# Tanh units of two, four and five pieces over two turns of a shared ring, in place of units of one size

## The chip, the cores and the metric

The kernel runs on one core of one Trainium2 chip. The metric is the device time of one execution in microseconds (us); the time given for a kernel is the median of its runs.

## What is computed

A gated cross-attention block and a quantised gated feed-forward block on `x` of 2 x 2048 x 512, in f32. The first block compares every one of the 4096 rows with each of 77 text rows by an additive score:

```python
h = jnp.tanh(txt_proj[:, None, :, :] + feat_proj[:, :, None, :] + b[None, None, :, :][..., 0, :])
rho = jnp.einsum('bftd,d->bft', h, w[:, 0])
rho = rho + (1.0 - qm)[:, None, :] * NEG
att = jax.nn.softmax(rho, axis=-1)
txt_h = jnp.einsum('bft,btd->bfd', att, textual_features)
```

`h` has 2 x 2048 x 77 x 512 elements, and each needs one add, one tanh and one multiply-add into a score. The feed-forward block behind it (1408 wide, with fake quantisation over whole tensors) is not touched by the change.

## The kernel before

The 512 channels lie on the 128 partitions in EC = 4 parts (e). A **piece** p is one e and one text row t: `feat` of that e, a few hundred to 2048 columns long (one column for each row of x), plus one column of `atxt` as a scalar for each partition. Pieces come in three stages of STAGE = 4 * 77 = 308: in the first a piece has 2048 columns (all rows of batch 0), in the second 1536 (most rows of batch 1), in the third 512 (the rest of batch 1).

Three engines pass a piece on through `ring`, a buffer of 18432 columns (9 pieces of the first stage, 12 of the second, 36 of the third):

- VectorE writes the sum of piece p into its place in the ring (`add_text`, L764, one instruction for each piece) and counts up `sums_ready`. Before it writes, it waits until the piece that stood there has been scored (`free_at`, semaphore `scored`).
- ScalarE takes a **unit** of several neighbouring pieces, waits for the sum of the last of them, and runs tanh over the unit in place in one instruction (L549), which counts up `tanh_done`.
- TensorE waits at the first piece of a unit for its tanh, and then scores piece after piece (`score`, L1167 in the first two stages, L1172 in the third), each counting up `scored`. In the first two stages four (three) groups of 32 output columns work side by side on one piece, in the third on four pieces.

`UNITS` is the list of (first piece, number of pieces, width), `place(p)` the columns of a piece. Here each unit has one of NSLOT = 3 slots of 6144 columns: 3 pieces of the first stage, 4 of the second, 12 of the third.

All three engines run one instruction stream each, in the order of the program. Between the adds VectorE has much other work at fixed piece numbers: quantising the weights of the feed-forward block in 15 jobs of four steps over four pieces (`QUANT_AT`: L839, L843, L845, L850, L856), their copies (`WCOPY_AT`), copies of projections (`FEAT_COPY_AT`, L646), statistics, row maxima and norms of the rows of x, and the softmax of the stages that are done (L780 to L806). TensorE has projections (`FEAT_AT`, L1105, one step at every second piece for part of each 77), transposes, and 30 short matmuls ahead of the third unit from the end (`keep_warm(30, 0)`). The first 9 pieces (EARLY) are made in another way. Behind the last score a chain of small steps leads into the feed-forward block.

Of the kernel before, what the change touches and what calls it, by code (L numbers as in the profile page):

```python
# [5 lines left out]
def flamingo_gated_block(nc, x, ctx_in, q_mask, g_xattn, g_ffn, Ws, W, w, b, Wcw, bcw, Wcb, bcb,  # L6
# [31 lines left out]
    STAGE = EC * T  # L38
    PIECES = 3 * STAGE
    PER_B, LAST = STAGE, 2 * STAGE  # L40
    WIDTH = (S, S - 512, 512)
    SLOT, NSLOT = 3 * S, 3
    UNITS = []
    for stage, sizes in enumerate(([3] * (STAGE // 3) + [STAGE % 3], [4] * (STAGE // 4), [12] * (STAGE // 12) + [4] * 2)):
        for n in sizes:
            UNITS.append((sum(u[1] for u in UNITS), n, WIDTH[stage]))
    assert sum(u[1] for u in UNITS) == PIECES
    UNIT_OF = [u for u, (_, n, _) in enumerate(UNITS) for _ in range(n)]
    EARLY, FIRST = 9, 6
    KG = -(-T // 32)  # L50
# [10 lines left out]
    with stack:  # L61
# [9 lines left out]
        R0 = NSLOT * SLOT  # L71
        ring = big[:, 0:R0]
# [196 lines left out]


        def place(p):
            first, n, width = UNITS[UNIT_OF[p]]
            col = UNIT_OF[p] % NSLOT * SLOT + (p - first) * width
            return slice(col, col + width)

        def free_at(p):
            u = UNIT_OF[p]
            if u < NSLOT:
                return 0
            first, _, width = UNITS[u]  # L280
            before, n, old = UNITS[u - NSLOT]
            return before + min(n, -(-(p + 1 - first) * width // old))

        MAX0_AT = {12 + 4 * i: i for i in range(BT)}
        TEXT_AT = {8 + 8 * (e - 1): e for e in range(1, EC)}
# [25 lines left out]
        def feats_before(p):  # L311
            if p >= LAST:
                return len(FEATS)
            return sum(bt * EC + e < p // T + 1 for bt, e, part, _, _ in FEATS[:-2])
# [165 lines left out]
        def _(act):  # L480
# [58 lines left out]
            def exp_scores(bt, c):  # L539
                act.wait_ge(shifted, Q4 * bt + c + 1)  # L540
                es = e_sb[:, c, 0:ROWQ[bt] * KG * 32]
                nc.scalar.activation(es, es, ACT.Exp).then_inc(exp_done, 1)

            for u in range(UNIT_OF[EARLY], len(UNITS)):
                first, n, width = UNITS[u]
                at = u % NSLOT * SLOT
                unit = ring[:, at:at + n * width]
                act.wait_ge(sums_ready, first + n - EARLY)
                nc.scalar.activation(unit, unit, ACT.Tanh).then_inc(tanh_done, 1)  # L549
                if u in EXP_AFTER:  # L550
                    exp_scores(*EXP_AFTER[u])
# [83 lines left out]
        def _(dve):  # L635
# [117 lines left out]
            def add_text(p):  # L753
                e, t = p // T % EC, p % T
                if p < PER_B:
                    src, bt = feat[:, e % 2, :], 0
                elif p < LAST:
                    src, bt = feat[:, e % 2, 0:S - 512], 1
                else:
                    home, col = LAST_FEAT[e]  # L760
                    src, bt = feat[:, home, col:col + 512], 1
                if free_at(p):
                    dve.wait_ge(scored, free_at(p))
                v.tensor_scalar(ring[:, place(p)], src, atxt[:, e, bt * T + t:bt * T + t + 1], None,  # L764
                                ALU.add).then_inc(sums_ready, 1)
# [320 lines left out]
        def _(pe):  # L1086
# [69 lines left out]
            def score(p):  # L1156

                e, t = p // T % EC, p % T
                unit = ring[:, place(p)]
                if p < EARLY:  # L1160
                    pe.wait_ge(early_done, p + 1)
                elif p == UNITS[UNIT_OF[p]][0]:
                    pe.wait_ge(tanh_done, UNIT_OF[p] + 1 - UNIT_OF[EARLY])
                if p < LAST:
                    k, g = t // 32, t % 32
                    for part in range(Q4 if p < PER_B else Q4 - 1):
                        last = mm(bank(k)[32 * part:32 * part + 32, :], wslide[:, e, 31 - g:63 - g],  # L1167
                                  unit[:, part * 512:(part + 1) * 512], start=(e == 0 and g == 0), stop=True,
                                  skip_group_check=True)
                else:  # L1170
                    j, g = t % JT, t // JT
                    last = mm(bank(LB)[32 * j:32 * j + 32, :], wslide[:, e, 31 - g:63 - g], unit,  # L1172
                              start=(e == 0 and g == 0), stop=True, skip_group_check=True)
                last.then_inc(scored, 1)
# [201 lines left out]
```

## Time and profile before

| | us |
|---|---|
| median of 3 runs (lowest to highest) | 1362.23 (1361.23 to 1362.76) |
| the profiled execution | 1363.06 |
| its span | 1360.9 |
| ScalarE busy in the span | 1244.6 (91%) |
| VectorE busy | 1171.8 (86%) |
| TensorE busy | 1115.1 (82%) |
| first tanh unit starts | 49.07 |
| last score done, about | 1109.2 |

The profile is of one execution. A row of a group gives the engine, the line, what it writes and reads, how often, the busy time and the mean of one, and the idle time of the engine just before it with what ended it. A row of the timeline gives the start, the length from the start of the first to the end of the last of the merged instructions, and in brackets the idle time before the first. An instruction's duration holds a part that overlaps the next one, so the distance between two starts is shorter than a duration.

### The profile page before, as it was taken

Reading aid. Unit: us, or ns where it says so; the run is one execution under the profiler, and the core shown is the slowest. Engines: PE = TensorE matmul, PEld = TensorE weight load, DVE = VectorE, ACT = ScalarE, POOL = GpSimd, SP = SyncE. Lnnn points to the kernel's source line nnn. Section 1 sums busy time; section 2 is a strip of 40 time slices with the busy share of each in tenths; the row PEclk is TensorE's granted clock in tenths of the full one; section 3 lists DMA queues with packets and bytes.
Section 4 is the critical chain, followed back from the end, with each engine's and each line's share of the span. In section 5 each row is a group of like instructions: output and inputs, shape, how many; then the busy total and the mean of one; then the engine's idle time right before and its main releaser. Section 6 shows DMA issues by size and latency. Waiting matters only on the chain.

```text
span 1360.9 us, 17126 instructions
## 1 busy us (share of the span) xinstructions
PE 1115.1 (82%) x7046; PEld 356.6 (26%) x7046; DVE 1171.8 (86%) x1689; ACT 1244.6 (91%) x454; POOL 14.0 (1%) x32
## 2 busy tenths in 40 slices
PE   7897678788776787789798798697676689999999
PEld 5321111111221121122122122121111145444444
DVE  7988999988999999788989888777899968888777
ACT  5999999999999999999999999999999966555695
POOL 4000000000000000000000000000000000000000
PEclk9999899899889999899999999999989899999999
DMA  7000011100111001000000100000000005733197
GB/s 226 1 16 10 23 54 55 54 9 8 39 39 39 17 16 37 1 0 1 1 22 22 45 1 1 0 0 0 1 1 0 1 2 136 226 79 85 55 344 243
DMA packets 45250, 65.13 MB, mean 48 GB/s; under 512 B 19019, under 2 KB 21339, under 8 KB 45173
## 3 DMA queue, kind: packets, MB, share of 16 engines
q1 hardware_dynamic: 44272, 63.72, 14.8%
q8 instruction: 55, 0.90, 0.3%
q10 hardware_dynamic: 197, 0.32, 0.1%
q14 instruction: 22, 0.18, 0.0%
q0 software_dynamic: 704, 0.01, 0.0%
HBM read 46.20 MB, written 14.16 MB: 44 GB/s over the span
## 4 chain that ended last, share of the span: by engine, by line
ACT 74%; PE 17%; DVE 6%; DMA 1%; issue 1%; SPq 0%; DVEq 0%
ACT big L549 73%; PE ps L1308 10%; PE ps L1345 5%; DVE big L764 3%; DMA wgu<-in_x_dram 1%; DMA aux<-aux 1%; PE ps L1172 0%; PE ps L1283 0%; DVE bn L682 0%; ACT big L504 0%; SPq L350 0%; DVE block_sums L806 0%; DVE aux L800 0%; ACT big L533 0%; DVE wgu L690 0%
## 5 line engine op out<-in xcount | busy, mean ns | idle before, releaser
L549 ACT ACTIVATE big<-big 128x6144 f32<-128x6144 f32 x204 | 1056.5, 5268 | 0.4 <-DVE big L764 0.4
L764 DVE TENSOR_SCALAR big<-big,atxt 128x1536 f32<-128x1536 f32 (+2 forms) x915 | 795.4, 922 | 120.4 <-PE ps L1167 115.7
L1167 PE MATMUL ps<-big,wslide 128*32 128x512 f32 x4312 | 607.2, 620 | 186.6 <-ACT big L549 184.5
L1167 PEld LDWEIGHTS ps<-big,wslide 128*32 128x32 f32 x4312 | 132.0, 111 | 603.7 <-ACT big L549 311.9
L1308 PE MATMUL ps<-aux,wgu 128*128 128x512 bf16 x672 | 145.4, 379 | 0.9 <-DMA aux<-aux 0.9
L1105 PE MATMUL ps<-big,aux 128*128 128x512 f32 x256 | 140.6, 639 | 1.5 <-ACT big L490 1.2
L595 ACT ACTIVATE aux<-ps,sgux 128x512 f32<-128x512 f32 x87 | 59.7, 687 | 68.9 <-PE ps L1308 65.1
L1172 PE MATMUL ps<-big,wslide 128*32 128x512 f32 x616 | 88.1, 685 | 41.3 <-ACT big L549 41.3
L1308 PEld LDWEIGHTS ps<-aux,wgu 128*128 128x128 bf16 x672 | 65.6, 98 | 80.2 <-DMA aux<-aux 1.4
L1022 DVE SCALAR_TENSOR_TENSOR big<-ps,sgux,aux 128x512 f32<-128x512 f32 x87 | 65.3, 750 | 18.4 <-PE ps L1308 14.1
L1345 PE MATMUL ps<-wd,wgu 128*128 128x512 bf16 x341 | 73.8, 379 | 0.3 <-DVE wgu L1054 0.3
L1105 PEld LDWEIGHTS ps<-big,aux 128*128 128x128 f32 x256 | 39.1, 188 | 100.1 <-issue 98.3
L1025 DVE TENSOR_REDUCE hm<-big 128x1 f32<-128x512 f32 x87 | 59.7, 686 | 3.0
L613 ACT ACTIVATE big<-big,gmax 128x1408 int16<-128x1408 f32 (+2 forms) x33 | 46.3, 1418 | 3.2 <-DVE gmax L984 3.2
L1172 PEld LDWEIGHTS ps<-big,wslide 128*32 128x32 f32 x616 | 19.8, 119 | 105.7 <-ACT big L549 63.7
L1345 PEld LDWEIGHTS ps<-wd,wgu 128*128 128x128 bf16 x341 | 33.3, 98 | 40.4 <-issue 0.4
L1069 DVE TENSOR_TENSOR aux<-ps,aux 128x512 f32<-128x512 f32 x31 | 21.1, 682 | 12.2 <-DMA out_dram<-aux 9.5
L622 ACT ACTIVATE aux<-aux,resB,resA 128x512 f32<-128x512 f32 x32 | 25.7, 803 | 3.6 <-DVE aux L1072 2.9
L569 ACT ACTIVATE aux<-aux,ab 128x512 int16<-128x512 f32 x32 | 25.6, 803 | 3.7 <-DVE ab L991 3.7
L1118 PE MATMUL ps<-identb 128*128 128x128 bf16 x348 | 22.9, 229 | 0.3 <-DVE cols L700 0.3
L1054 DVE TENSOR_SCALAR wgu<-big 128x1408 bf16<-128x1408 int16 (+2 forms) x33 | 17.9, 542 | 5.8 <-ACT big L613 5.5
L1118 PEld LDWEIGHTS ps<-identb 128*128 128x128 bf16 x348 | 22.1, 104 | 2.4 <-issue 2.0
(174 smaller groups left out, 419.8 us busy)
## 6 DMA issues: line engine op xcount, KB each, us to landing
aux<-in_x_dram SPq DMA_DIRECT2D x96, 256.0 KB, 2.8
out_dram<-aux SPq DMA_DIRECT2D x31, 256.0 KB, 3.7
hidden_spill<-big SPq DMA_DIRECT2D x6, 768.0 KB, 4.4
big<-hidden_spill SPq DMA_DIRECT2D x6, 768.0 KB, 7.3
wgu<-in_x_dram SPq DMA_DIRECT2D x11, 256.0 KB, 7.5
aux<-in_L_ffn_w_gate_dram SPq DMA_DIRECT2D x11, 256.0 KB, 2.6
aux<-in_L_ffn_w_up_dram SPq DMA_DIRECT2D x11, 256.0 KB, 2.9
aux<-in_L_ffn_w_down_dram SPq DMA_DIRECT2D x4, 704.0 KB, 4.0
```

The lines of the kernel that those rows point to most:

```text
L549: nc.scalar.activation(unit, unit, ACT.Tanh).then_inc(tanh_done, 1)
L595: nc.scalar.activation(sg[:, m % 2, :], bank(m % 3), ACT.Silu, scale=sgux[:, i, 0:1])\
L613: nc.scalar.activation(h_int[:, slot2[q], c0:c1, j, 0:P], part, ACT.Copy, scale=gmax[:, 3:4])\
L764: v.tensor_scalar(ring[:, place(p)], src, atxt[:, e, bt * T + t:bt * T + t + 1], None, ALU.add).then_inc(sums_ready, 1)
L1022: v.scalar_tensor_tensor(h_slots[:, rb % SLOTS, i, :], bank(3 + m % 3), sgux[:, i, 1:2], sg[:, m % 2, :], ALU.mult, ALU.mult).then_inc(h_r ...
L1025: v.tensor_reduce(hm[:, m:m + 1], h_slots[:, rb % SLOTS, i, :], AX, ALU.max, apply_absolute_value=True).then_inc(dve_step, 1)
L1105: last = mm(bank(FB[n % 2]), w_sb[:, k, e * P:(e + 1) * P], xnT[:, k, part * 512:(part + 1) * 512], start=(k == 0), stop=(k == EC - 1), sk ...
L1118: mm(bank(to)[:, 0:P], identb[:, :], identb[:, :], start=True, stop=True)
L1167: last = mm(bank(k)[32 * part:32 * part + 32, :], wslide[:, e, 31 - g:63 - g], unit[:, part * 512:(part + 1) * 512], start=(e == 0 and g = ...
L1172: last = mm(bank(LB)[32 * j:32 * j + 32, :], wslide[:, e, 31 - g:63 - g], unit, start=(e == 0 and g == 0), stop=True, skip_group_check=True)
L1308: last = mm(bank(3 * g + m % 3), wgu8[:, 2 * k + g, i * P:(i + 1) * P], xqT[:, rb % 2, k, :], start=(k == 0), stop=(k == EC - 1))
L1345: last = mm(bank(n % 6), hq[:, q % 2, i, j * P:(j + 1) * P], wd[:, i, :], start=(i == 0), stop=(i == IC - 1))
```

## The change

Units no longer have slots. A piece's place follows from its number alone, round the ring of its stage (`FROM` is where a stage begins in the ring), and a unit may have any size, as long as it lies in one stretch or is cut in two equal halves at the end of the ring; then one instruction takes both halves through an access pattern of two segments. In the first stage two turns of the ring (18 pieces) make units of 4, 4, 2, 4, 4 pieces, where they made six of 3. In the second (24 pieces, 12 in a turn) 5, 5, 4, 5, 5 in place of six of 4, and in the third (72 pieces) 15, 15, 12, 15, 15 in place of six of 12.

```diff
+    RINGS = tuple(NSLOT * SLOT // width for width in WIDTH)
+    FROM = [0]
+    for s in range(2):
+        end = (FROM[s] + STAGE - 1) % RINGS[s] + 1
+        FROM.append(-(-end * WIDTH[s] // WIDTH[s + 1]) % RINGS[s + 1])
+    SIZES = ([3] * 3 + [4, 4, 2, 4, 4] * 16 + [4, 4, 2, 1],
+             [5, 4] + [5, 5, 4, 5, 5] * 12 + [5, 5, 1],
+             [3] + [15, 15, 12, 15, 15] * 4 + [9, 4, 4])
     UNITS = []
-    for stage, sizes in enumerate(([3] * (STAGE // 3) + [STAGE % 3], [4] * (STAGE // 4), [12] * (STAGE // 12) + [4] * 2)):
+    for stage, sizes in enumerate(SIZES):
...
         def place(p):
-            first, n, width = UNITS[UNIT_OF[p]]
-            col = UNIT_OF[p] % NSLOT * SLOT + (p - first) * width
-            return slice(col, col + width)
+            stage = p // STAGE
+            col = (FROM[stage] + p - stage * STAGE) % RINGS[stage] * WIDTH[stage]
+            return slice(col, col + WIDTH[stage])
+
+        def unit_of_ring(u):
+            first, n, width = UNITS[u]
+            a, z = place(first), place(first + n - 1)
+            if a.start < z.stop:
+                assert z.stop - a.start == n * width
+                return ring[:, a.start:z.stop]
+            half = n // 2 * width
+            assert 2 * half == n * width and z.stop == half and a.start + half == R0
+            return ring.rearrange("p (s c) -> p s c", c=half)[:, 0:R0 // half:R0 // half - 1, :]
+
+        owner, freed = {}, []
+        for p in range(PIECES):
+            cols = range(place(p).start // 512, place(p).stop // 512)
+            freed.append(max((owner[c] + 1 for c in cols if c in owner), default=0))
+            owner.update((c, p) for c in cols)

         def free_at(p):
...
+            return freed[p]
...
             for u in range(UNIT_OF[EARLY], len(UNITS)):
                 first, n, width = UNITS[u]
-                at = u % NSLOT * SLOT
-                unit = ring[:, at:at + n * width]
+                unit = unit_of_ring(u)
                 act.wait_ge(sums_ready, first + n - EARLY)
                 nc.scalar.activation(unit, unit, ACT.Tanh).then_inc(tanh_done, 1)
```

The tanh units run on ScalarE. Before, from the first unit behind the early pieces (6144 is 3 pieces of 2048; the exps at L542 belong to the softmax):

```order
L533 ACTIVATE big<-big 128x3x1024
L536 ACTIVATE tg<-scal 128x2
L537 ACTIVATE sig<-scal 128x2
L549 ACTIVATE big<-big 128x6144 x99
L549 ACTIVATE big<-big 128x4096
L549 ACTIVATE big<-big 128x6144 x10
L542 ACTIVATE big<-big 128x384
```

The same place of ScalarE with the change (lines move down by 19 or 20):

```order
L553 ACTIVATE big<-big 128x3x1024
L556 ACTIVATE tg<-scal 128x2
L557 ACTIVATE sig<-scal 128x2
L568 ACTIVATE big<-big 128x8192 x2
L568 ACTIVATE big<-big 128x2x2048
L568 ACTIVATE big<-big 128x8192 x4
L568 ACTIVATE big<-big 128x2x2048
L568 ACTIVATE big<-big 128x8192 x4
```

Units of 8192 columns come four in a row, with one of two segments of 2048 between them. In all there are 173 tanh instructions behind the early pieces where there were 204.

On TensorE, at the end of the third stage (L1172 the scores of single pieces, L1118 the short matmuls), before:

```order
L1172 MATMUL ps<-big,wslide 32x512 x176
L1118 MATMUL ps<-identb 128x128 x30
L1172 MATMUL ps<-big,wslide 32x512 x20
L1179 MATMUL ps<-ident,big 128x128 x4
L1118 MATMUL ps<-identb 128x128 x140
```

With the change:

```order
L1191 MATMUL ps<-big,wslide 32x512 x179
L1137 MATMUL ps<-identb 128x128 x30
L1191 MATMUL ps<-big,wslide 32x512 x17
L1198 MATMUL ps<-ident,big 128x128 x4
L1137 MATMUL ps<-identb 128x128 x140
```

The 30 short matmuls now stand ahead of a unit of 9 pieces, behind one of 15. The rest of TensorE's stream, and all of VectorE's, SyncE's and GpSimd's, keeps its order; there only what a wait asks for is new.

## Rows read from the trace of the kernel before

**Rows 1.** The page: tanh units, costliest group; idle time before them behind the second bar.

```profile
L549 ACT ACTIVATE big<-big 128x6144 f32<-128x6144 f32 x204 | 1056.5, 5268 | 0.4 <-DVE big L764 0.4
L764 DVE TENSOR_SCALAR big<-big,atxt 128x1536 f32<-128x1536 f32 (+2 forms) x915 | 795.4, 922 | 120.4 <-PE ps L1167 115.7
```

**Rows 2.** The chain that ended last, in order of time: start, length, what.

```profile
49.16 571.99 ACT big L549 x110
```

**Rows 3.** ScalarE's groups by form: busy us, mean ns of one, idle before.

```profile
L549 ACT ACTIVATE big<-big 128x6144 f32<-128x6144 f32 x201 | 1049.5, 5310 | 0.4 <-DVE big L764 0.4
...
L549 ACT ACTIVATE big<-big 128x2048 f32<-128x2048 f32 x2 | 3.7, 1891 | 0.0
...
L530 ACT ACTIVATE big<-big 128x3072 f32<-128x3072 f32 x1 | 2.8, 2765 | 2.0 <-DVE big L729 2.0
```

**Rows 4.** VectorE's groups by form, 49 to 1105 us: the adds of the three stages.

```profile
L764 DVE TENSOR_SCALAR big<-big,atxt 128x2048 f32<-128x2048 f32 x296 | 372.3, 1281 | 49.1 <-PE ps L1167 47.3
L764 DVE TENSOR_SCALAR big<-big,atxt 128x1536 f32<-128x1536 f32 x308 | 296.1, 1015 | 66.4 <-PE ps L1167 66.2
L764 DVE TENSOR_SCALAR big<-big,atxt 128x512 f32<-128x512 f32 x308 | 123.4, 481 | 4.8 <-PE ps L1172 2.6 <-PE ps L1167 2.2
```

**Rows 5.** Timeline at 299 us: start, length, what; a slot handed from tanh to add.

```profile
299.39 31.38 ACT L549 ACTIVATE big<-big 128x6144 f32<-128x6144 f32 x6
299.54 1.06 PE L1167 MATMUL ps<-big,wslide 128*32 128x512 f32 x8 [1.23 <-ACT big L549]
...
300.54 1.13 PE L1105 MATMUL ps<-big,aux 128*128 128x512 f32 x2
300.68 1.29 DVE L764 TENSOR_SCALAR big<-big,atxt 128x2048 f32<-128x2048 f32 x1 [1.01 <-PE ps L1167]
...
301.59 1.92 PE L1167 MATMUL ps<-big,wslide 128*32 128x512 f32 x16
```

**Rows 6.** Timeline, ScalarE and VectorE, first stage: first and last of 13 low leads.

```profile
69.93 10.53 ACT L549 ACTIVATE big<-big 128x6144 f32<-128x6144 f32 x2
...
71.19 2.47 DVE L764 TENSOR_SCALAR big<-big,atxt 128x2048 f32<-128x2048 f32 x2
...
508.03 10.53 ACT L549 ACTIVATE big<-big 128x6144 f32<-128x6144 f32 x2
...
509.23 1.28 DVE L764 TENSOR_SCALAR big<-big,atxt 128x2048 f32<-128x2048 f32 x1
```

**Rows 7.** Timeline, second stage: the lowest of 9 low leads, and the last.

```profile
721.35 1.02 DVE L764 TENSOR_SCALAR big<-big,atxt 128x1536 f32<-128x1536 f32 x1 [0.95 <-PE ps L1167]
722.28 1.61 DVE L839 TENSOR_REDUCE wsc<-aux 128x1 f32<-128x1408 f32 x1
...
730.10 3.80 DVE L764 TENSOR_SCALAR big<-big,atxt 128x1536 f32<-128x1536 f32 x4
...
727.02 10.53 ACT L549 ACTIVATE big<-big 128x6144 f32<-128x6144 f32 x2
...
916.41 1.02 DVE L764 TENSOR_SCALAR big<-big,atxt 128x1536 f32<-128x1536 f32 x1 [0.95 <-PE ps L1167]
...
914.82 10.53 ACT L549 ACTIVATE big<-big 128x6144 f32<-128x6144 f32 x2
```

**Rows 8.** Timeline, third stage: the only tanh unit that waited; adds behind it.

```profile
1078.66 20.67 DVE L764 TENSOR_SCALAR big<-big,atxt 128x512 f32<-128x512 f32 x52
1083.53 24.58 ACT L549 ACTIVATE big<-big 128x6144 f32<-128x6144 f32 x6 [0.36 <-DVE big L764]
```

**Rows 9.** Timeline, TensorE at the end of the third stage.

```profile
1099.35 2.78 PE L1172 MATMUL ps<-big,wslide 128*32 128x512 f32 x24 [0.73 <-ACT big L549]
...
1102.06 1.85 PE L1118 MATMUL ps<-identb 128*128 128x128 bf16 x30
```

**Rows 10.** Timeline, start of the first stage: the first adds, and the first unit.

```profile
48.81 3.67 DVE L764 TENSOR_SCALAR big<-big,atxt 128x2048 f32<-128x2048 f32 x3
...
49.07 20.96 ACT L549 ACTIVATE big<-big 128x6144 f32<-128x6144 f32 x4
```

More of the change, by code:

```diff
@@ L42, in flamingo_gated_block @@
     SLOT, NSLOT = 3 * S, 3
+    RINGS = tuple(NSLOT * SLOT // width for width in WIDTH)
[6 more added lines that the diff above has]
+             [3] + [15, 15, 12, 15, 15] * 4 + [9, 4, 4])
     UNITS = []
-    for stage, sizes in enumerate(([3] * (STAGE // 3) + [STAGE % 3], [4] * (STAGE // 4), [12] * (STAGE // 12) + [4] * 2)):
+    for stage, sizes in enumerate(SIZES):
+        assert sum(sizes) == STAGE
         for n in sizes:
@@ L271, in place @@
         def place(p):
-            first, n, width = UNITS[UNIT_OF[p]]
-            col = UNIT_OF[p] % NSLOT * SLOT + (p - first) * width
-            return slice(col, col + width)
-        def free_at(p):
[L277 to L282, printed above, removed]
+            stage = p // STAGE
[15 more added lines that the diff above has]
+            owner.update((c, p) for c in cols)
+        def free_at(p):
+            return freed[p]
         MAX0_AT = {12 + 4 * i: i for i in range(BT)}
```

## The prediction

> **What bounds the kernel now.** First the page's costliest groups [rows 1]: 204 tanh instructions on ScalarE take 1056 us of a span of 1360.9 us, with 0.4 us of idle time before all of them together. The chain in order of time [rows 2] says the same: 110 tanh units follow each other for 571.99 us with nothing between. So from 49 us to the end of the third stage ScalarE's tanh is the path, and the two things that count are how long it works and whether it ever has to wait. VectorE is next: its adds stand idle for 120 us in all, nearly all of it waiting for a place in the ring [rows 1]. That idle time is what pays for its other work, and it is not spread evenly.
>
> **The saving.** 571.99 us for 109 units of 6144 columns and one of 4096 makes 5.216 us from one start of a 6144 unit to the next; its duration is 5310 ns [rows 3], so 94 ns overlap. Between the forms of 6144 and 2048 columns [rows 3] a column costs (5310 - 1891) / 4096 = 0.835 ns, which leaves 5.216 - 6144 x 0.000835 = 0.09 us for an instruction by itself. The columns stay the same, and 204 - 173 = 31 instructions go: 31 x 0.09 = 2.8 us. All of it lies on the path. New run times follow: 4 pieces of 2048 in 6.93 us, 2 in 3.51, 7680 columns in 6.50.
>
> 32 of the new units have two segments. No row has two, but one tanh has three of 1024 [rows 3]: it takes 2765 ns where 3072 columns at 0.835 ns and the 0.18 us that the duration of a 6144 unit holds besides make 2745. So a cut costs 0 to 20 ns, 0.6 us at the most over all units; I take zero.
>
> **What the sizes cost: lead.** The ring stays the same, so a larger unit in tanh leaves fewer places for what comes next. The measure is the lead: how long before a unit's tanh starts its last sum is ready. At zero, ScalarE waits.
>
> A place is handed on like this [rows 5]. A unit starts at 299.39 as the one before it ends; the first score of that one starts at 299.54 and takes 1.06 us, and VectorE writes the first freed place at 300.68: 1.29 us after 299.39. The next add comes 1.20 us later (two adds in 2.47 us less one of 1.28 [rows 6]); in the second stage 0.93, in the third 0.40 (52 adds in 20.67 us [rows 8]). An add itself lasts 1.28, 1.02 and 0.48 us [rows 4].
>
> First stage, nothing else on VectorE. Before, a unit's three places came free two runs ahead of its tanh: lead 10.43 - (1.29 + 2 x 1.20 + 1.28) = 5.46 us. With the change the five units of two turns stand differently:
> - The first and second need three places that come free one run of 6.93 us ahead: 6.93 - 4.97 = 1.96, a loss of 3.5 each.
> - The third (of 2) needs one place in 6.93 us: 4.36, a loss of 1.1.
> - The fourth needs one place in the short run of the 2: 3.51 - 2.57 = 0.94, a loss of 4.5.
> - The fifth has by its places 4.4, but TensorE must first score four pieces at 0.86 us and two more behind them, often with a projection step of 1.05 us between every two (300.54 to 301.59 [rows 5]): 0.15 + 5 x 0.86 + 2.1 + 1.3 of 10.44 us leave about 2.6, a loss of 2.9.
>
> Mean loss 3.1 us. The same for the second stage (before: 10.43 - 1.29 - 3 x 0.93 - 1.02 = 5.33; after: 2.33 twice, 3.26 twice, 1.98): 2.7. And for the third (before: twelve adds in two runs, 4.30; after: nine adds in 6.50, 1.56 twice; six, 2.75 twice; six in 5.22, 1.47): 2.3.
>
> Now what lead the trace has. Each tanh start is set against the end of that unit's last add. The worst place shows how it is lost [rows 7]: at 721.35 an add takes a place as soon as it is free, and up to 732.04, the second of the four adds at 730.10, seven adds need 6 x 0.93 + 1.02 = 6.6 us, but a quantising job and a copy stand between them, 4.1 us more. Tanh starts at 727.02 + 5.22 = 732.24: lead 0.20. Where such a dip is deeper than what the change takes away from the lead, ScalarE waits for the difference; once it has waited, VectorE is that much ahead again, so each dip is paid once, at its lowest unit.
>
> - First stage, lost 3.1: 13 dips go below, from 2.68 (75.14 less 72.46) to 2.73 (513.24 less 510.51) [rows 6]; the lowest is 2.01 at 346.3. The 13 shortfalls add up to 6.2 us.
> - Second stage, lost 2.7: 9 dips, the lowest 0.20, the last 2.60 (920.03 less 917.43) [rows 7]. Together 7.0 us.
> - Third stage, lost 2.3: in effect one long dip of eight units, down to the one unit that waited already, with VectorE's adds running on without a break [rows 8]. 2.3 us.
>
> **Sum of these waits 15.5 us**, in some two dozen places. Bounds, from the same leads: by the least-losing unit of each stage (1.1, 2.1, 1.55) 4.9 us, by the most-losing (4.5, 3.35, 2.85) 33 us. I take the means, as which unit meets which dip is a matter of chance.
>
> **The two ends.** At the start, the first unit needs a fourth add, which starts at 48.81 and lasts 1.28, where tanh started at 49.07 [rows 10]: 50.09 - 49.07 = 1.0 us. At the end, TensorE scored twelve pieces in 2.78 us and ran the 30 short matmuls in 1.85 [rows 9], within a tanh of 5.22 us. Now it has fifteen (3.5 us) and the 30 within a unit of nine pieces (3.93 us): 0.15 + 3.5 + 1.85 is 1.6 late. It has 13 further pieces at 0.23 us, 3.0 us, to score while ScalarE takes 3.6 for its last two units, so 0.9 us stay. Between 0 and 1.6; I take 0.9. The feed-forward block behind it does not change.
>
> **Sum:** -2.8 + 1.0 + 15.5 + 0.9 = **+14.6 us**. The profiled execution (1363.06, 2.2 above its span) would become 1377.7; the median of the runs is 0.8 below it, so 1376.9.
>
> **The rivals.**
>
> *Faster: ScalarE never waits.* VectorE's idle time of 120 us [rows 1] absorbs every dip, and only the 31 instructions count: 1362.2 - 2.8 = 1359.4. For it: one unit in 204 waited. It decides if the loss of lead stays below 0.2 us in the second stage and nothing in the third [rows 7, 8]. Against it: the first unit is late by the start alone, the idle time lies where places are missing and cannot be saved up, and the lead at 1083.53 is already gone. The Trainium skill (Perfetto Trace Analysis, Optimizing Scalar/DVE Operations) holds that grouping into larger operations can improve throughput when the engine is saturated, and gives about 93 ns of access overhead for ScalarE on SBUF; by it the change would come out here, and what the trace shows of the overhead agrees. Chance 0.05.
>
> *Shallow: few dips meet a tight unit.* The least losses, 4.9 us, and nothing at the tail: 1362.2 - 2.8 + 1.0 + 4.9 = 1365.3; up to 1370. For it: the third unit of five has much room. Against it: two of five always lose three or more. Chance 0.11.
>
> *VectorE becomes the bound.* Dips that follow each other are paid again and again: most-losing units, 33 us, 1362 - 2.8 + 1.9 + 33 = 1394; from 1387 on. For it: VectorE's adds in the third stage run without a break [rows 8]. Against it: 115 us of idle adds in the first two [rows 4]. Chance 0.09.
>
> *The forecast:* waits of 9 to 25 us, 1370 to 1387. Chance 0.75.
>
> **How the numbers follow.** The range reaches from the shallow case's low end to a little beyond the forecast's upper one: 1366 to 1388. About 0.2% (2.7 us) is what a measurement here can tell from no change. Faster by more than that takes the first rival nearly whole: 0.03. Within it lie the rest of that rival and a corner of the shallow one: 0.04. Slower: 0.93.
>
> **What would show it.** Right: 173 tanh instructions, about 1054 us of busy time for them; idle time before them of 10 to 25 us, released by the adds, in 20 to 30 places of 0.1 to 2.5 us each, about as much in the second stage as in the first, the first wait 1.0 us at the first unit; VectorE's idle time for places smaller only a little. The time from the last score on is unchanged. Wrong: no idle time before tanh (first rival), or two-segment units that take more than 3.7 us for 4096 columns; or waits whose last add had itself waited for a late score, so that TensorE and not VectorE's other work sets them.

## The result and the profile after

The changed kernel takes 1384.34 us (median; 1382.81 to 1385.85), the one before on the same chip 1361.86: a ratio of 1.0165 with a 95% interval of 1.0153 to 1.0178. It is 22.5 us slower, where +14.6 was forecast. The profiled execution takes 1384.22 us, its span is 1382.0, 21.1 us longer than that of before; what the traces explain is this 21.1.

The page's costliest groups after the change (columns as in [rows 1]):

```profile
L568 ACT ACTIVATE big<-big 128x7680 f32<-128x7680 f32 (+4 forms) x173 | 1056.9, 6190 | 21.0 <-DVE big L783 20.9
L783 DVE TENSOR_SCALAR big<-big,atxt 128x1536 f32<-128x1536 f32 (+2 forms) x915 | 795.5, 922 | 140.0 <-PE ps L1186 134.8
```

ScalarE's tanh now stands idle for 21.0 us where it had 0.4. The waits of ScalarE by what ended them (us, times, longest) say that one kind does it:

```profile
ACT big L568 <- DVE big L783: 20.9, 27, 2.3
```

Followed unit by unit along the timeline there are 29 idle places before tanh, of 0.05 to 2.34 us: the first unit's, 15 more in the first stage (10.2 us), 8 in the second (5.8) and 5 in the third (4.0). In the chain in order of time the longest piece of tanh alone is now

```profile
843.78 171.93 ACT big L568 x29
```

where one piece held 110 units and 571.99 us [rows 2]. The chain that ended last has changed hands, in shares of the span, before and then after:

```profile
ACT 74%; PE 17%; DVE 6%; DMA 1%; issue 1%; SPq 0%; DVEq 0%
```

```profile
ACT 51%; PE 29%; DVE 18%; issue 2%; DMA 0%; ACTq 0%; DVEq 0%
```

ScalarE had three quarters of it and has half. The rest of the time before the last score now goes through adds and scores, nearly all of which were hidden before.

The tanh units by form, as [rows 3]:

```profile
L568 ACT ACTIVATE big<-big 128x8192 f32<-128x8192 f32 x66 | 459.9, 7026 | 11.2 <-DVE big L783 11.2
L568 ACT ACTIVATE big<-big 128x7680 f32<-128x7680 f32 x67 | 438.6, 6605 | 9.8 <-DVE big L783 9.7
L568 ACT ACTIVATE big<-big 128x6144 f32<-128x6144 f32 x17 | 90.4, 5320 | 0.0
L568 ACT ACTIVATE big<-big 128x4096 f32<-128x4096 f32 x17 | 61.4, 3612 | 0.0
```

Only the large units wait. By their places in the ring, 16 of the 17 units of 6144 columns and all 17 of 4096 have two segments, 33 where the prediction counted 32: 5320 ns where 6144 columns in one took 5310 [rows 3]; the one unit of 4096 of before took 3594, now 3612. A cut costs 10 to 20 ns, some 0.5 us over all of them.

Start and end of the stretch, timeline:

```profile
48.68 3.67 DVE L783 TENSOR_SCALAR big<-big,atxt 128x2048 f32<-128x2048 f32 x3
...
49.99 13.96 ACT L568 ACTIVATE big<-big 128x8192 f32<-128x8192 f32 x2 [0.96 <-DVE big L783]
```

```profile
1125.31 1.85 PE L1137 MATMUL ps<-identb 128*128 128x128 bf16 x30
...
1127.09 4.48 PE L1191 MATMUL ps<-big,wslide 128*32 128x512 f32 x34
...
1131.68 0.75 DVE L833 TENSOR_SCALAR big<-ps,neg_last 128x512 f32<-128x512 f32 x1 [9.30 <-PE ps L1191]
```

The first unit waits 0.96 us for its fourth add, the first of the three in the row above [rows 10]. At the end the short matmuls begin at 1125.31 and the scores behind them run past the last tanh, which ends at 1129.23: the step behind the last score comes 2.45 us after that tanh, where it came 1.34 after it before. That is 1.1 us.

### The profile page after: what moved, and what is told of

The parts are those of the page before. It is cut to its first block, busy times and chain, and to the rows that moved or that the text cites. A ratio compares the mean times of both kernels' runs of the same rounds, so it can differ in the third digit from the quotient of the medians.

```text
span 1382.0 us, 17072 instructions
## 1 busy us (share of the span) xinstructions
PE 1128.5 (82%) x7025; PEld 363.8 (26%) x7046; DVE 1172.3 (85%) x1689; ACT 1244.8 (90%) x423; POOL 14.1 (1%) x32
## 4 chain that ended last, share of the span: by engine, by line
ACT 51%; PE 29%; DVE 18%; issue 2%; DMA 0%; ACTq 0%; DVEq 0%
ACT big L568 51%; PE ps L1327 10%; DVE big L783 10%; PE ps L1186 7%; PE ps L1364 5%; PE ps L1124 3%; PE ps L1191 1%; DVE wsc L858 1%; DVE bn L701 1%; DVE aux L869 1%; PE ps L1302 0%; DVE aux L875 0%; DVE big L665 0%; DVE wgu L709 0%; DVE mxn L714 0%
## 5 line engine op out<-in xcount | busy, mean ns | idle before, releaser
L568 ACT ACTIVATE big<-big 128x7680 f32<-128x7680 f32 (+4 forms) x173 | 1056.9, 6190 | 21.0 <-DVE big L783 20.9
L1186 PE MATMUL ps<-big,wslide 128*32 128x512 f32 x4312 | 617.1, 634 | 194.9 <-ACT big L568 193.1
L1186 PEld LDWEIGHTS ps<-big,wslide 128*32 128x32 f32 x4312 | 137.7, 114 | 614.3 <-issue 320.4
L1191 PE MATMUL ps<-big,wslide 128*32 128x512 f32 x616 | 93.5, 693 | 40.9 <-ACT big L568 40.9
L1191 PEld LDWEIGHTS ps<-big,wslide 128*32 128x32 f32 x616 | 21.8, 122 | 107.3 <-ACT big L568 58.6
L1137 PEld LDWEIGHTS ps<-identb 128*128 128x128 bf16 x348 | 22.5, 105 | 2.4 <-issue 2.0
```

Of the source, the lines that this page charges most:

```text
L1137: mm(bank(to)[:, 0:P], identb[:, :], identb[:, :], start=True, stop=True)
```

## Experiments

**Which stage costs what.** e1 has the new places round the ring, but units of the old sizes; e2, e3 and e4 give one stage each the new sizes. The edit of e1 against the changed kernel (the others keep one of the removed rows):

```diff
-    SIZES = ([3] * 3 + [4, 4, 2, 4, 4] * 16 + [4, 4, 2, 1],
-             [5, 4] + [5, 5, 4, 5, 5] * 12 + [5, 5, 1],
-             [3] + [15, 15, 12, 15, 15] * 4 + [9, 4, 4])
+    SIZES = ([3] * 102 + [2],
+             [5, 4] + [4] * 74 + [3],
+             [3] + [12] * 24 + [9, 4, 4])
```

e1, places alone:

> The new placement in the ring, but units of 3, 4 and 12 pieces as before (a few odd ones at the joints: 5 and 4 at the start of the second stage, 9 at the end of the third). Lead theory (a larger unit leaves VectorE less lead, and dips in the lead become waits): 203 to 205 tanh instructions, 0 to 1 us of idle time before them, within 0.2% of the kernel before, 1361.9 us. Rival (the new placement, its other waits for a place, costs by itself): slower than 1365.

e2, first stage:

> New sizes in the first stage alone. Lead theory as forecast (waits 1.0 and 6.2 us, 16 instructions less, 1.4 us saved): 1361.9 + 5.8 = 1367.7. As the profile of the whole change has it (16 waits of 11.5 us, the lost overlap of 0.09 us at each, 1.4 saved): 1361.9 + 11.6 = 1373.5. Theory of TensorE's clock (waits beyond the forecast come where its clock fell just before): the latter, with clock drops ahead of the waits that the forecast had not; the time of the other stages as before.

e3, second stage:

> New sizes in the second stage alone. Lead theory as forecast: waits 7.0 us, 12 instructions less (1.1 us): 1361.9 + 5.9 = 1367.8. As the whole change's profile has it (9 waits of 5.8 us and 0.8 of lost overlap): 1361.9 + 5.5 = 1367.4. These agree here; if the stages were not independent (lead carried over from the first), it would be 2 us away from both.

e4, third stage:

> New sizes in the third stage alone, 3 instructions less. Lead theory as forecast: waits 2.3, tail 0.9, saved 0.3: 1361.9 + 2.9 = 1364.8. As the whole change's profile has it (5 waits of 4.0 us, 0.5 lost overlap, tail 1.1): 1361.9 + 5.3 = 1367.2.

Beside before at 1362.0 on that chip: e1 1364.22 (ratio 1.0007 to 1.0026), e2 1378.72 (1.0101 to 1.0132), e3 1368.68 (1.0037 to 1.0069), e4 1367.11 (1.0023 to 1.0047). The tanh rows of the pages of e1, e2, e3 and e4, in this order:

```profile
L568 ACT ACTIVATE big<-big 128x6144 f32<-128x6144 f32 (+3 forms) x205 | 1056.8, 5243 | 2.1 <-DVE big L783 2.1
```

```profile
L568 ACT ACTIVATE big<-big 128x6144 f32<-128x6144 f32 (+4 forms) x189 | 1057.6, 5693 | 12.9 <-DVE big L783 12.8
```

```profile
L568 ACT ACTIVATE big<-big 128x6144 f32<-128x6144 f32 (+3 forms) x193 | 1057.1, 5603 | 5.8 <-DVE big L783 5.6
```

```profile
L568 ACT ACTIVATE big<-big 128x6144 f32<-128x6144 f32 (+3 forms) x201 | 1056.9, 5376 | 3.8 <-DVE big L783 3.8
```

Idle time before tanh appears in the stage that has the new sizes, and the kernel gets longer. Against e1 the medians put the cost of the sizes at 14.5 us in the first stage, 4.5 in the second, 2.9 in the third; with the 2.2 of e1 itself that makes 24.1, near the 22.5 of all at once. The working of the prediction gives, stage by stage (saving, start, waits and tail sorted by where they lie), 5.8, 5.9 and 2.9, and nothing for the places: second and third come out near, **the first is short, by 8.7 us in these medians**. e2 lies above both of its expectations. How much is missing is less sure than that something is: the four executions of e2 go from 1375.71 to 1379.25, and its profile is of the fastest, while the ten of e1 go from 1363.11 to 1366.40, with the profile of the slowest. In the changed kernel's own trace the first stage is 5.5 us above its forecast: 4.0 of idle time (10.2 for 6.2) and 16 lost overlaps of 0.094, which come up below. What e1 pays is three waits of 0.40, 0.84 and 0.85 us in the third stage, 2.1 where 0 to 1 was expected and where before had the one of 0.36 [rows 8]; why the new places alone give these stays open.

**The price of an instruction.** e11 is e1 with the first stage in units of two pieces, `[3] * 3 + [2] * 149 + [1]`: 50 more instructions over the same columns.

> e1 (places round the ring, old sizes) with the first stage in units of two pieces: about 50 more tanh instructions for the same columns, and more free places for the adds. The price of an instruction by itself, worked out ahead as 0.09 us: 50 x 0.09 = 4.5 us, so about 1368.7 beside 1364.2 for e1, waits as in e1 (some 2 us, third stage only). If the start of an instruction is hidden behind the one before it, the time stays at that of e1, 1364.

1369.08 us, 4.9 above e1 (4.5 expected). A stretch of the timeline without waits, of e11 and then of e1:

```profile
237.72 94.81 ACT L568 ACTIVATE big<-big 128x4096 f32<-128x4096 f32 x27
```

```profile
237.22 93.96 ACT L568 ACTIVATE big<-big 128x6144 f32<-128x6144 f32 x18
```

The first holds 26 steps and one duration of 3.60 us: 3.508 us from start to start. The second gives (93.96 - 5.31) / 17 = 5.215. So a column costs 0.834 ns, and an instruction by itself 3.508 - 4096 x 0.000834 = 0.09 us, as worked out ahead. The price is real and lies on the path.

**Is it the lead?** e7 is the changed kernel with two reductions on VectorE ahead of each of five neighbouring adds, at four quiet places of the second stage (pieces 528, 548, 588, 602); e8 does the same to the kernel before. Nothing reads what they write.

```diff
+            EXTRA = [p for at in (528, 548, 588, 602) for p in range(at, at + 5)]
...
+                if p in EXTRA:
+                    for k in range(2):
+                        at = 2 * EXTRA.index(p) + k
+                        v.tensor_reduce(scrap[:, at:at + 1], w_sb[:, 0, :], AX, ALU.max)
```

e7:

> The changed kernel with added work on VectorE at four quiet places of the second stage (pieces 528, 548, 588, 602): two reductions of 0.59 us ahead of each of five adds, results not used, 23.7 us of VectorE time in all. Lead theory: at each place five adds and ten reductions take 10.6 us against 6.5 us of tanh, and a lead of 2 to 3.3 us is there to pay with, so each place gives waits of 1 to 2 us: 4 to 9 us more than the changed kernel's 1384.3. Rival (VectorE has 140 us of idle time to take it up): same time.

e8:

> The same added work in the kernel before. Lead theory: the lead is 5.3 us at these places, more than the 4.1 us that each costs, so no wait comes and the time stays within 0.2% of 1361.9. Rival (any work added to VectorE is paid): 4 to 9 us more here too.

e7 takes 1394.09 us (ratio 1.0210 to 1.0255), 9.8 more than the changed kernel and a little over the 4 to 9 expected; e8 1361.69 (0.9991 to 1.0010), the time of before. ScalarE's timeline over the last places, e7:

```profile
877.25 24.82 ACT L569 ACTIVATE big<-big 128x7680 f32<-128x7680 f32 x4 [2.35 <-DVE big L784]
903.65 13.10 ACT L569 ACTIVATE big<-big 128x7680 f32<-128x7680 f32 x2 [1.59 <-DVE big L784]
...
974.98 6.61 ACT L569 ACTIVATE big<-big 128x7680 f32<-128x7680 f32 x1 [1.27 <-DVE big L784]
```

The changed kernel there:

```profile
868.51 122.47 ACT L568 ACTIVATE big<-big 128x7680 f32<-128x7680 f32 x21
```

And e8:

```profile
846.62 146.19 ACT L550 ACTIVATE big<-big 128x6144 f32<-128x6144 f32 x28
```

The same 25 us of VectorE work (40 reductions, 1.27 us for two) disappear in the lead of the units of four pieces and stop tanh again and again in units of five. VectorE's idle time, 140 us in the changed kernel, does not help: it isn't idle where the lead is short.

**Late scores.** The changed kernel's trace shows a place in the third stage that VectorE's other work explains only in part. All engines, from 1009 us:

```profile
1009.06 13.13 ACT L568 ACTIVATE big<-big 128x7680 f32<-128x7680 f32 x2
...
1015.75 1.91 PE L1191 MATMUL ps<-big,wslide 128*32 128x512 f32 x2 [3.72 <-ACT big L568]
...
1017.71 0.48 DVE L783 TENSOR_SCALAR big<-big,atxt 128x512 f32<-128x512 f32 x1 [1.29 <-PE ps L1191]
...
1020.38 0.88 DVE L783 TENSOR_SCALAR big<-big,atxt 128x512 f32<-128x512 f32 x2 [2.19 <-PE ps L1191]
...
1022.04 4.83 DVE L783 TENSOR_SCALAR big<-big,atxt 128x512 f32<-128x512 f32 x12
...
1024.53 6.61 ACT L568 ACTIVATE big<-big 128x7680 f32<-128x7680 f32 x1 [2.34 <-DVE big L783]
```

The same time in windows (us, busy time and count of PE, PEld, DVE, ACT, POOL, then the granted clock, DMA share, GB/s):

```profile
1008.00:1014.80 6.80, 2.78 (x24) 0.68 (x24) 6.80 (x19) 6.80 (x2) 0.00 (x0) 1.00 0.00 0
1014.80:1021.60 6.80, 5.85 (x17) 1.25 (x17) 3.32 (x9) 6.80 (x2) 0.00 (x0) 0.50 0.00 0
1021.60:1027.00 5.40, 5.40 (x48) 1.75 (x49) 5.37 (x15) 3.06 (x2) 0.00 (x0) 1.00 0.00 0
```

TensorE was busy for 2.78 of 6.80 us and stood for 3.72 us waiting for a tanh; then its granted clock is 0.50, the level of 1.2 GHz, for just the stretch in which it scores the next unit. The adds wait 1.29 and 2.19 us for scores, and with softmax steps between them the next tanh is 2.34 us late.

Theory A was that such stretches make up the missing time. e5 and e6 put matmuls of zero weights, which add nothing to the scores, on TensorE ahead of each unit, in the changed kernel and in the one before:

```diff
+                if p >= 40 and p == UNITS[UNIT_OF[p]][0]:
+                    for _ in range(1 if p < LAST else 2):
+                        for part in range(4):
+                            mm(bank(t // 32 if p < LAST else LB)[32 * part:32 * part + 32, :],
+                               wslide[:, :, :].rearrange("p e c -> p (e c)")[:, 32:64], w_sb[:, 0, 0:512],
+                               start=False, stop=True, skip_group_check=True)
```

e5:

> The changed kernel with filler on TensorE: ahead of each unit's wait for its tanh, from piece 40 on, four matmuls with zero weights (8 in the third stage) that add nothing to the scores and keep the engine busy. Clock theory (the dips in the lead explain about 16 us of waits; the rest comes from scores that are late because TensorE's granted clock fell to half): mean granted clock from 49 to 1128 us near 1, idle time before tanh down from 21.0 to 15 to 17 us, time 1376 to 1379. Rival (VectorE's other work sets all the waits, the clock none): idle time 21 us or more, as the fillers can only delay scores, 1384 or more.

e6:

> The same filler in the kernel before. Clock theory: its lead of up to 5.4 us absorbs late scores either way, so the time stays within 0.2% of 1361.9, with the clock near 1. Rival (the filler helps or hurts by itself, for example in the feed-forward block or by delaying scores): more than 3 us from it.

Both missed. e5 takes 1400.86 us with 31.5 us of idle time before tanh, e6 1380.35 with 12.8, at a granted clock of 0.999. In e6 the waits lie at 632 to 660, 723 to 743 and 837 to 846 us, in the second stage, and from 645 to 660 us projections stand between the scores: with the filling added TensorE is late by itself. So this filling costs time by itself, and e5 says nothing on the theory. e9 and e10 fill less, and not where projections are: two sets of four ahead of units of more than two pieces in the first stage, one ahead of units of more than three in the second, two in the third, none from the fourth-last unit on. Their edit is that of e5 and e6 but for the condition and the number:

```diff
+                first, n, _ = UNITS[UNIT_OF[p]]
+                if p >= 40 and p == first:
+                    for _ in range(0 if p >= UNITS[-4][0] else 2 if p >= LAST else 0 if any(q in FEAT_AT for q in range(max(first - 5, 0), first + n)) else ((2 if n > 2 else 0) if p < PER_B else (1 if n > 3 else 0))):
...
```

e9:

> The changed kernel, with matmuls of zero weights (they add nothing to the scores) ahead of a unit's first score while TensorE would stand waiting for that unit's tanh, as in e5, but fewer and none where projections are near: two sets of four ahead of units of more than two pieces in the first stage, one ahead of units of more than three in the second, two in the third, none before the last four units. Theory A (about 8 us of the 21 us of idle time before tanh come from scores that are late because the granted clock stands at half): fewer and shorter half-clock stretches, idle time before tanh 14 to 17 us in some 25 places, time 1374 to 1379. Theory B (VectorE's own work makes all of the idle time, and the clock is beside the point): idle time 21 us or more, time 1384 or more.

e10:

> The kernel before with the same sparse zero-weight matmuls, as the price of the filling itself. Both theories: its lead is large, so within 0.2% of before (1362), no idle time before tanh beyond 1 us, granted clock at or near full. If it is slower, the filling has a price of its own and e9 can't tell the two theories apart.

e10 takes 1362.20 us (0.9994 to 1.0014), no tanh waits, and its granted clock is 0.996: to the kernel before this filling costs nothing, and a better clock is worth nothing. That it is as free where the lead is short isn't shown by this; what e9 gains is net of what the filling may cost there. e9 takes 1380.07 us (1.0115 to 1.0146), 4.3 less than the changed kernel. Its tanh row:

```profile
L568 ACT ACTIVATE big<-big 128x7680 f32<-128x7680 f32 (+4 forms) x173 | 1057.4, 6191 | 16.8 <-DVE big L783 16.3
```

The idle time before tanh is 4.2 us smaller, and the time by about as much. Theory B, under which the clock doesn't matter, is out; theory A's idle time is met at its upper edge, its time is missed by 1 us, and half of the 8 us that it put down to the clock came back. The three stages in windows, the changed kernel and then e9:

```profile
49.00:575.00 526.00, 396.19 (x2680) 102.73 (x2679) 461.30 (x510) 514.81 (x83) 0.00 (x0) 0.92 0.09 27
575.00:990.00 415.00, 351.28 (x2036) 88.89 (x2039) 342.26 (x408) 409.18 (x73) 0.00 (x0) 0.97 0.02 8
990.00:1128.00 138.00, 97.13 (x663) 24.91 (x661) 128.09 (x318) 134.02 (x28) 0.00 (x0) 0.88 0.00 1
```

```profile
49.00:575.00 526.00, 434.20 (x3116) 115.98 (x3112) 462.25 (x511) 517.01 (x83) 0.00 (x0) 0.95 0.09 27
575.00:990.00 415.00, 376.65 (x2315) 97.28 (x2310) 342.85 (x413) 409.19 (x73) 0.00 (x0) 0.98 0.02 8
990.00:1125.00 135.00, 115.76 (x979) 34.52 (x975) 125.86 (x314) 133.26 (x27) 0.00 (x0) 0.99 0.00 1
```

At the lower level stands twice the share that is missing from 1.00. Over the three stages that is 84 + 25 + 33 = 142 us in the changed kernel and 53 + 17 + 3 = 73 in e9. The idle time before tanh falls where the clock rises: from 11.2 to 9.3 us in the first stage, the start included, and from 4.0 to 1.7 in the third, and stays at 5.8 in the second. There the longest wait, 2.15 us at 709.49 in the changed kernel, becomes 0.71 in e9, but two units further on e9 waits 0.83 us where the changed kernel doesn't, with projections between the scores, the clock at 1.00 and TensorE busy without a break from 705 to 720 us: there its own work is late.

Single places say it both ways. At 1014 us the clock stays at 1.00 in e9, and the unit that waited 2.34 us waits

```profile
1020.59 6.62 ACT L568 ACTIVATE big<-big 128x7680 f32<-128x7680 f32 x1 [0.24 <-DVE big L783]
```

At 232 us it is e9 whose clock is at half (a window, then ScalarE's timeline):

```profile
232.00:238.50 6.50, 6.00 (x22) 1.62 (x22) 3.58 (x4) 6.50 (x2) 0.00 (x0) 0.50 0.00 0
```

```profile
240.96 7.03 ACT L568 ACTIVATE big<-big 128x8192 f32<-128x8192 f32 x1 [1.60 <-DVE big L783]
```

In the changed kernel, which has no such stretch there, the same unit doesn't wait:

```profile
224.59 24.38 ACT L568 ACTIVATE big<-big 128x4096 f32<-128x4096 f32 x4
```

Against that, six places of the first stage have the same wait in both kernels, to 0.01 us (1.13 at 355.58 is the longest; together 2.8): those are VectorE's own. Nine others, 7.5 us in the changed kernel, differ from their counterparts in e9 (seven are shorter there, and two, behind the stretch at 232 us, longer). Only TensorE's stream differs between the two kernels, so its timing has a part in them. e9 still has 53 us at the lower level in that stage, and no version with none ran: how much of the 7.5 us would stay at full clock is open.

## Why the prediction came out as it did

The result lies inside the range, the direction was right, and the mechanism, lead lost to larger units, is what e7 and e8 show. The sum is 7.9 us short. The result lies inside because the range is 22 us wide, 3.7 us below its upper end, and the second stage, put 1.2 us too high, hides a part of the miss. Term by term:

- **Saving, -2.8.** The price is right (e11), but the busy time of tanh did not fall: 1056.9 us after, 1056.5 before. A unit that waits can't overlap the one ahead of it, so each wait costs the 94 ns of overlap besides its idle time. 28 more waits x 0.094 = 2.6 us, which takes the saving back. The prediction worked out both numbers and didn't put them together. 0.6 us is left over, about what 33 cuts of 10 to 20 ns make, which the prediction had put at zero; but the busy time of e9, with the same units, differs from the changed kernel's by 0.5 too.
- **Start, +1.0.** 0.96. Right.
- **Waits, +15.5.** Idle time before tanh is 20.0 without the start, 0.4 of it there before. This is the step that failed, and mostly in the first stage: 6.2 forecast, 10.2 in the trace. The second came out below its forecast (5.8 for 7.0), the third above (4.0 for 2.3). The arithmetic took scores to come at their usual pace and the leads of the trace before as they stood. But in the changed kernel TensorE stands longer at a time (193.1 + 40.9 us waiting for the tanh of 173 units, for 184.5 + 41.3 with 204), and its granted clock is low for longer: 142 us at the lower level, where before has 79 by windows of its own three stages (0.95, 1.00 and 0.90), and e1 and e8, which have the old sizes, about 100 in the same way. The late scores meet a lead that no longer absorbs them. e9 gets 4.2 us back: 2.3 in the third stage, more than its excess, and 1.9 of the first stage's 4.0. The prediction named late scores as what would make it wrong, and gave them no price. A second cause is not ruled out for the rest of the first stage. Of its 15 waits six, 4.6 us, lie at the fourth unit of five, to which the prediction had given the largest loss of lead, 4.5 us, before it went on with the mean of 3.1 for all; no run tells the mean from the clock there.
- **Tail, +0.9.** 1.1. Right.
- **New places, no term.** e1 pays 2.2 us for them alone. In the changed kernel's trace they can't be told from the waits of the third stage.

Together -2.8 + 2.6 + 1.0 + 19.6 + 1.1 = 21.5 us, and the part behind the last score is about 1 us shorter in this execution; the spans differ by 21.1.

Three of the signs given failed. The busy time of tanh was 1056.9 us and not about 1054. The waits were not about the same in the first two stages. And VectorE's idle time for places did not get smaller but grew, from 120.4 to 140.0 us: its work is the same and the stretch is 20 us longer. A sign of being wrong, waits whose last add had itself come after a late score, was met in part, as at 1014 us.

The rival *faster* is out: the bubbles came at once. The Trainium skill (Perfetto Trace Analysis, Optimizing Scalar/DVE Operations) says that grouping into larger operations can improve throughput if the engine is saturated, with about 93 ns of overhead for ScalarE on SBUF. The overhead agrees (0.09 us in e11). The engine was saturated, and here the grouping lost 1.65%, because the lead that it took was worth more than the instructions that it saved. The same page of the Trainium skill (Perfetto Trace Analysis, Optimization Strategy) says that consistent bubbles, the same gap repeating on the engine that should be saturated, can mean that there isn't enough SBUF or PSUM for the next tile. This case agrees in part: the 29 gaps came with larger units in a ring of the same size, but they are uneven, 0.05 to 2.34 us.

*VectorE becomes the bound* did not come about either: the second stage has runs such as the 21 units at 868.51 without a wait. *Shallow*, with 4.9 us of waits and at most 1370 us, is out by the 20.0 us of waits and 1384.34.

## What to carry to other kernels

Before instructions are made larger in a buffer of fixed size, count what each saves and set against it the lead that is left: how long before its start the last input is ready, and how often that already dips below what will be lost. A dip that cost nothing before then costs what it falls short, plus the overlap with the instruction ahead. And an engine that is made to wait longer between bursts may come back at a lower clock: where lead was the cover for that, price it too.

## What the runs showed of the hardware

With the lead of the old sizes TensorE's lower clock cost nothing: the kernel before with filling has a granted clock of 0.996 over the span and 1362.20 us, without it about 0.97 and 1361.78. The same filling in the changed kernel, with 0.974 for 0.949, is worth 4.3 us. And a wait costs more than its idle time: tanh in 31 fewer instructions, 29 of them with a gap ahead, was busy for as long as before.
